# A row-tile stream ahead of the edge counts of a three-layer graph network

**Profiler page.** One profiled execution on the slowest core, in us unless ns is written; L12 is line 12 of the kernel. 1 busy time (PEld: TensorE's weight loads), 2 busy tenths in 40 slices (PEclk: granted clock), 3 DMA queues, 4 the chain that ended last, 5 costly groups with the idle time before them and its releaser, 6 DMA issues.

```text
span 1558.9 us, 24504 instructions
## 1 busy us (share of the span) xinstructions
PE 1492.0 (96%) x8678; PEld 850.1 (55%) x8678; DVE 756.9 (49%) x1473; ACT 378.6 (24%) x628; POOL 31.0 (2%) x48
## 2 busy tenths in 40 slices
PE   1499999999999999999999999999999999999997
PEld 1344455555555555565656565656555555656564
DVE  7688866366456637934242424243423233332413
ACT  6787861211111122211212020202021111111110
POOL 2400000000000000000000000000000000000000
PEclk9799999999999999999999999999999999999998
DMA  6100001232224121211111111111210202020100
GB/s 206 44 13 13 25 13 48 80 115 68 85 75 127 57 64 39 69 55 41 48 41 47 40 47 40 47 40 47 57 31 27 66 8 73 0 73 16 30 16 16
DMA packets 97595, 79.92 MB, mean 51 GB/s; under 512 B 5158, under 2 KB 86004, under 8 KB 97536
## 3 DMA queue, kind: packets, MB, share of 16 engines
q1 hardware_dynamic: 88560, 71.47, 15.0%
q10 hardware_dynamic: 8976, 7.68, 1.6%
HBM read 74.79 MB, written 3.84 MB: 50 GB/s over the span
## 4 chain that ended last, share of the span: by engine, by line
PE 95%; DVE 3%; ACT 1%; issue 1%; DMA 0%; SPq 0%; POOL 0%; DVEq 0%; ACTq 0%
PE trio L1574 24%; PE pair L1548 24%; PE trio L1423 13%; PE trio L1492 12%; PE trio L1566 8%; PE trio L1445 5%; PE trio L1392 3%; PE pair L1402 2%; PE trio L1482 1%; PE trio L1429 1%; DVE part L934 1%; PE trio L1607 1%; DVE tile_max L999 0%; ACT h_a L686 0%; ACT h_b L677 0%
## 5 line engine op out<-in xcount | busy, mean ns | idle before, releaser
L1574 PE MATMUL trio<-counts,late 128*128 (+4 forms) x2160 | 382.5, 339 | 0.0
L1574 PEld LDWEIGHTS trio<-counts,late 128*128 (+2 forms) x2160 | 211.2, 98 | 169.0
L1101 DVE SCALAR_TENSOR_TENSOR late<-pair,sc,late 128x384 f16<-128x384 f32 x120 | 74.2, 618 | 291.9 <-ACT late L796 289.8
L1548 PE MATMUL pair<-w_split,h_b 128*128 128x384 f16 (+1 forms) x1260 | 205.7, 326 | 0.0
L1423 PE MATMUL trio<-h_a,w_split 128*128 128x416 f16 x1134 | 204.3, 339 | 0.0
L1492 PE MATMUL trio<-counts,h_b 128*128 128x416 f16 (+3 forms) x1080 | 190.8, 339 | 0.0
L796 ACT ACTIVATE late<-pair,sc 128x384 f16<-128x384 f32 x120 | 69.8, 581 | 448.9 <-PE pair L1548 448.9
L1548 PE MATMUL pair<-w_split,h_a 128*128 128x384 f16 (+1 forms) x1080 | 176.5, 326 | 0.0
L1271 DVE SCALAR_TENSOR_TENSOR part<-trio,sc,inv 128x416 f32<-128x416 f32 (+1 forms) x108 | 70.4, 652 | 206.3 <-PE trio L1574 203.8
L1548 PEld LDWEIGHTS pair<-w_split,h_b 128*128 (+2 forms) x1260 | 126.6, 100 | 78.5
L1423 PEld LDWEIGHTS trio<-h_a,w_split 128*128 128x128 f16 x1134 | 109.4, 97 | 87.3
(11 more groups left out here) (191 smaller groups left out, 1066.9 us busy)
## 6 DMA issues: line engine op xcount, KB each, us to landing
w_split<-in_L_gnn_w_rel_dram SPq DMA_DIRECT2D x42, 448.0 KB, 3.8
late<-in_L_gnn_w_rel_dram SPq DMA_DIRECT2D x36, 256.0 KB, 3.2
w_split<-in_L_gnn_w_rel_dram SPq DMA_DIRECT2D x21, 384.0 KB, 3.0
late<-in_L_gnn_w_rel_dram SPq DMA_DIRECT2D x18, 384.0 KB, 3.1
late<-in_L_gnn_w_rel_dram SPq DMA_DIRECT2D x18, 192.0 KB, 2.8
h_b<-in_x_dram SPq DMA_DIRECT2D x6, 576.0 KB
out_dram<-h_b ACTq DMA_DIRECT2D x6, 576.0 KB
h_b<-in_L_gnn_w_root_dram SPq DMA_DIRECT2D x1, 3136.0 KB, 15.0
```

The costliest lines, as they stand in the source:

```text
L1101: V.scalar_tensor_tensor(out=lo, in0=pair[0:rows, bank, 0:RELS * P], scalar=c_(l, M_SCALE)[0:rows], in1=hi, op0=ALU.mult, op1=ALU.subtract ...
L1548: last = M.matmul(pair[0:rows, bank, 0:RELS * P], h_in[l][:, ph, k, bass.ds(j * P, rows)], w_split[:, k, pw, 0:RELS, :].rearrange("p m e - ...
L1574: last = M.matmul(trio[:, slot, c, 0:cw], msgs[pm][0:rows, bass.ds(j, 1), r * P:(r + 1) * P].rearrange("p j e -> p (j e)"), counts[0:rows, ...
```

**Timings so far.**

| what | us |
|---|---|
| median of 3 runs | 1561.53 (1561.33 to 1564.4) |
| profiled execution, its own time | 1560.65 |
| its span in the profile | 1558.9 |
| TensorE busy (share of the span) | 1492.0 (96%) |
| VectorE busy | 756.9 (49%) |
| ScalarE busy | 378.6 (24%) |
| GpSimd busy | 31.0 (2%) |
| mean granted TensorE clock | 0.991 |

**Reference program.**

```python
h = jnp.maximum(_layernorm(x, axis=-1), 0.0)
h = jnp.concatenate([h, node_emb[node_type]], axis=-1)
# for each of three layers:
xw = jnp.einsum('nd,rde->rne', h, w_rel)
count = segment_sum(onehot(edge_type), dst)
inv = jnp.where(count > 0, 1.0 / jnp.maximum(count, 1.0), 0.0)
msg = xw[edge_type, src] * inv[dst, edge_type][:, None]
h = relu(segment_sum(msg, dst) + h @ w_root + bias)
# at the end: x + h
```

**Patch.**

- `x` is loaded by the sync queue in four pieces (tiles 0 to 3, 4 to 6, 7 to 8, 9) behind the edges, with three semaphores; the root rows' load moves behind the code stores. `node_emb` comes also broadcast to all partitions, and its largest value is taken by VectorE itself.
- The statistics run in two parts (tiles 0 to 3, tiles 4 to 9), each with its own square root and Newton step.
- A row tile is normed, then turned in two halves of three transposes each, a half in one bank out of six. Twenty evictions and twenty low parts of 128 x 384 take the place of six times three chunks.
- Of the five zeroings three stand at ScalarE's start, one behind the keys, and the fifth is a VectorE memset at its start.
- GpSimd makes `hot_type`, `types_hot` and the high part of `h0n`; VectorE adds the codes' squares and fills their ones. The first join of maxima goes.
- The root weight's maximum is taken in seven pieces between the low parts, and the first four groups' one-hot rows before the last low parts.

```diff
+            sp.wait_ge(edges_in, 48)
+            sp.dma_start(x_sb[:, 0:X_FIRST, :], ...).then_inc(x_first_in, 16)
+            sp.dma_start(x_sb[:, X_FIRST:X_MID, :], ...).then_inc(x_mid_in, 16)
+            sp.dma_start(x_sb[:, X_MID:NODE_TILES - 1, :], ...).then_inc(x_in, 16)
...
-            sp.wait_ge(coded, 2)
+            sp.wait_ge(coded, 1)
...
+            sp.dma_start(root_rows..., w_root1...).then_inc(root_rows_in, 16)
...
+            pthen(pool.memset(hot_type[0:EMB_COLS], 0.0))
...
+            pthen(pool.memset(types_hot, 1.0))
...
+            join(1)
             for j in range(NODE_TILES):
+                pool.wait_ge(x_normed, j + 1)
+                pool.tensor_copy(h0n[0:rows, 0, j, :], x_sb[0:rows, j, :]).then_inc(h0n_hi, 1)
                 pool.wait_ge(h0n_hi, j + 1)
                 pool.tensor_tensor(h0n[0:rows, 1, j, :], x_sb[0:rows, j, :], h0n[0:rows, 0, j, :],
                                    ALU.subtract).then_inc(h0n_lo, 1)
...
+            def high_unit(u):
+                act.wait_ge(h0_ready, u + 1)
+                nc.scalar.activation(unit_part(u, 0), unit_sums(u), ACT.Copy).then_inc(h0_hi, 1)
...
+            roots_of(0)
+            for j in range(X_FIRST):
+                normed(j)
+                if j == 1:
+                    act.wait_ge(codes_in, 16 * CODES * PLACED)
+                for u in range(2 * j - 2, 2 * j):
+                    if u >= 0:
+                        high_unit(u)
+            for u in range(2 * X_FIRST - 2, 2 * X_FIRST):
+                high_unit(u)
+            roots_of(1)
             act.wait_ge(rows_kept, 1)
             source_rows(0, 0)
+            for j in range(X_FIRST, NODE_TILES):
+                normed(j)
+                if j > X_FIRST:
+                    for u in range(2 * j - 2, 2 * j):
+                        high_unit(u)
+            high_w0(0, own_fill(0, 0))
+            for u in range(UNITS - 2, UNITS):
+                high_unit(u)
+            high_w0(1, own_fill(0, 1))
...
+            for j in range(X_FIRST):
+                row_stats(j)
+            dve.wait_ge(squared, 1)
+            V.tensor_tensor(feats[:, 2, :], feats[:, 2, :], feats[:, 3, :], ALU.add)
+            variances(0)
+            V.memset(feats[:, 3, :], 1.0).then_inc(coded, 1)
...
+            low_unit(6)
+            low_unit(7)
+            dve.wait_ge(keys_kept, 4)
+            dve.wait_ge(root_rows_in, 16)
+            for k in range(ROW_TILES):
+                ins = root_max(k)
+                if k % 2 and k < 6:
+                    low_unit(7 + k)
+                    low_unit(8 + k)
+            then(ins)
+            joined(1, 0, tile_max[:, 0:ROW_TILES])
...
+            weight_scales_of(RELS)
+            low_unit(14)
+            low_unit(15)
+            for slot in range(RING):
+                hot_rows(slot, slot)
+            low_unit(16)
+            low_unit(17)
+            low_w0(0, own_fill(0, 0))
+            low_unit(18)
+            low_unit(19)
+            low_w0(1, own_fill(0, 1))
...
+            def turn_unit(u):
+                j, rows, k0 = unit_of(u)
+                pe.wait_ge(x_normed, j + 1)
+                if u >= UNIT_BANKS:
+                    pe.wait_ge(h0_lo, u - UNIT_BANKS + 1)
...
+            for u in range(2 * X_FIRST, UNITS):
+                turn_unit(u)
+            pe.wait_ge(h0_lo, UNITS)
```

More of the change, by code:

```diff
@@ L66 @@
 X_FIRST = 4
+X_MID = 7
+PARTS = ((0, X_FIRST), (X_FIRST, NODE_TILES))
+UNITS = 2 * NODE_TILES
+UNIT_K = IN_CH // P // 2
+UNIT_BANKS = 6
 ROUNDS = GROUPS // RING
@@ L144 @@
 START = (0, 0, 1)
-JOINS = 2 + 2 * RELS + 2 * LAST
+JOINS = 1 + 2 * RELS + 2 * LAST
 def degree_join(r):
-    return 3 + 2 * r
+    return 2 + 2 * r
 def weight_join(l, r=0):
-    return 4 + 2 * r if l == 0 else 1 + 2 * RELS + 2 * l
+    return 3 + 2 * r if l == 0 else 2 * RELS + 2 * l
 def top_join(l):
@@ L174, in group_of, with units_under @@
     return next(g for g in range(GROUPS) if step in steps_beside(g))
+def units_under(c):
+    return 2 * ((CHUNKS[c][0] + CHUNKS[c][1] - 1) // P + 1)
 def x_tiles_under(t):
@@ L317, in gnn_kernel @@
         RAW0 = ROW_TILES * P
+        emb_all = flat_w[:, 0:TYPES * TYPE_DIM]
         raw0 = [flat_w[:, b * RAW0:(b + 1) * RAW0] for b in range(2)]
@@ L391, in emb_bank, with unit_bank, unit_of, unit_sums @@
             return (trio[:, 1, 2] if o < T[0] else pair[:, o % 2])[0:EMB_COLS, 0:P]
+        def unit_bank(u):
+            return trio[:, u % UNIT_BANKS // 3, u % 3]
+        def unit_of(u):
+            j, half = divmod(u, 2)
+            rows = P if j < NODE_TILES - 1 else LAST_ROWS
+            return j, rows, UNIT_K * half
+        def unit_sums(u):
+            j, rows, k0 = unit_of(u)
+            return unit_bank(u)[:, 0:UNIT_K * P].rearrange("p (k n) -> p k n", k=UNIT_K)[:, :, 0:rows]
+        def unit_part(u, part_h):
+            j, rows, k0 = unit_of(u)
+            return h_a[:, part_h, k0:k0 + UNIT_K, j * P:j * P + rows]
         def batch_rows(b):
@@ L402, in batch_bank @@
             return pair[0:SUB, b % 2].rearrange("p (u c) -> p u c", u=SUBS)
-        edges_in, x_first_in, x_in, small_in = sem("edges_in"), sem("x_first_in"), sem("x_in"), sem("small_in")
+        edges_in, x_first_in, x_mid_in, x_in, small_in = sem("edges_in"), sem("x_first_in"), sem("x_mid_in"), sem("x_in"), sem("small_in")
+        zero_made, hot_made, typed, emb_all_in = sem("zero_made"), sem("hot_made"), sem("typed"), sem("emb_all_in")
         types_in, nodes_in, root_rows_in = sem("types_in"), sem("nodes_in"), sem("root_rows_in")
@@ L451, in _ @@
             sp.dma_start(emb, node_emb).then_inc(small_in, 16)
+            sp.dma_start(emb_all, node_emb.rearrange("a n -> (a n)").partition_broadcast(P)).then_inc(emb_all_in, 16)
             for l in range(LAYERS):
@@ L457, in _ @@
                              ).then_inc(types_in, 16)
-            sp.wait_ge(x_first_in, 16)
-            sp.dma_start(root_rows.rearrange("p (k e) -> p k e", k=ROW_TILES),
-                         w_root1.rearrange("(k p) e -> p k e", p=P)).then_inc(root_rows_in, 16)
+            sp.wait_ge(edges_in, 48)
+            sp.dma_start(x_sb[:, 0:X_FIRST, :],
+                         x[0:X_FIRST * P, :].rearrange("(j p) c -> p j c", p=P)).then_inc(x_first_in, 16)
+            sp.dma_start(x_sb[:, X_FIRST:X_MID, :],
+                         x[X_FIRST * P:X_MID * P, :].rearrange("(j p) c -> p j c", p=P)).then_inc(x_mid_in, 16)
+            sp.dma_start(x_sb[:, X_MID:NODE_TILES - 1, :],
+                         x[X_MID * P:FULL_ROWS, :].rearrange("(j p) c -> p j c", p=P)).then_inc(x_in, 16)
+            sp.dma_start(x_sb[0:LAST_ROWS, NODE_TILES - 1, :], x[FULL_ROWS:N, :]).then_inc(x_in, 16)
             sp.dma_start(type_n[:, 0:NODE_TILES - 1], node_type[0:FULL_ROWS].rearrange("(j p) -> p j", p=P),
@@ L472, in _ @@
                                  ).then_inc(codes_in, 16)
+            sp.dma_start(root_rows.rearrange("p (k e) -> p k e", k=ROW_TILES),
+                         w_root1.rearrange("(k p) e -> p k e", p=P)).then_inc(root_rows_in, 16)
             def fill_rows(q, l, m, kt):
@@ L571, in _ @@
             pool.memset(one, 1.0).then_inc(consts_made, 1)
-            pool.memset(zero, 0.0).then_inc(consts_made, 1)
             def join(n):
@@ L577, in join @@
                 pool.partition_all_reduce(over_all, local, P, RMAX).then_inc(max_over_all, 1)
[L579 to L584, removed]
             psteps = Steps(pool, pool_step)
@@ L604, in _ @@
                                is_sub.unsqueeze(2).broadcast_to([P, PATTERN_SUBS, P]), ALU.mult).then_inc(pattern_made, 1)
-            join(2)
+            pool.wait_ge(keys_kept, 4)
+            pool.wait_ge(types_in, 16 * 2 * TYPES)
+            pthen(pool.memset(hot_type[0:EMB_COLS], 0.0))
+            for n, at in enumerate((0, LO_ROW)):
+                pool.tensor_scalar(hot_type[at:at + TYPES], type_i[at:at + TYPES], part_id[at:at + TYPES], HOT,
+                                   ALU.is_equal, ALU.mult).then_inc(hot_made, 1)
+                pool.wait_ge(hot_made, n + 1)
+            pool.wait_ge(nodes_in, 32)
+            pthen(pool.memset(types_hot, 1.0))
+            for n in range(TYPES):
+                for at in range(n, P, LO_ROW):
+                    pool.tensor_scalar(types_hot[:, 0:NODE_TILES - 1, at], type_n[:, 0:NODE_TILES - 1], float(n), None,
+                                       ALU.is_equal)
+                    ins = pool.tensor_scalar(types_hot[0:LAST_ROWS, NODE_TILES - 1, at:at + 1],
+                                             type_n[0:LAST_ROWS, NODE_TILES - 1:NODE_TILES], float(n), None, ALU.is_equal)
+            ins.then_inc(typed, 1)
+            join(1)
             for j in range(NODE_TILES):
                 rows = P if j < NODE_TILES - 1 else LAST_ROWS
+                pool.wait_ge(x_normed, j + 1)
+                pool.tensor_copy(h0n[0:rows, 0, j, :], x_sb[0:rows, j, :]).then_inc(h0n_hi, 1)
```

(148 more changed lines are left out.)

**After the run.** About level: a run takes 0.27% more time than it did.

The changed kernel takes 1566.12 us (median of 14 runs, 1564.89 to 1566.62) against 1561.49 us before (median of 14 as well): a ratio of 1.0027, 95% interval 1.0019 to 1.0035. It is slower by about 4.6 us. Its profiled span is 1564.2 us, 5.3 us longer than before.

The account below looks back on a forecast made before the run. VectorE was taken to bound the path ahead of the groups: a start 8 to 9 us earlier, less 1.5 us given back to GpSimd's work, makes about minus 7.5 us, so 1554 us, range 1548 to 1560.

Parts of the forecast that it names:

- TensorE waits only before the first group, and the end moves with its start: From the first group on TensorE is nearly full (39.97 of 40 us), so only the path before 69.84 us counts.
- VectorE becomes the bound ahead of the groups, which start at 60 to 62 us: Before the groups, VectorE's remaining work after about 39 us sets their start, 8 to 9 us earlier than before.
- the sum: VectorE's work from near 39 us to the groups: low parts, root maximum, join and scales, one-hot rows, weight part; 21 us.
- GpSimd's h0n work gives back 1.5 us: GpSimd's copies and subtractions run some 30 us, reaching into the groups where VectorE is busy; 1.5 us taken off the gain.
- The strongest way to slower: One-hot rows slowed from 0.31 to 0.45 us over 30 groups, root maximum held 5 us: near 1565 us; slower 0.07.

**Why the prediction was wrong.**

The prediction was 1554 us (1548 to 1560), a gain of about 7.5; the kernel lost 4.6. The main cause is that GpSimd's `h0n` work, ten copies and ten subtractions that split layer 1's normed rows into two fp16 parts, fell into the groups (the 160 steps that count the edges) and held VectorE up there. With that work taken away from GpSimd and the order of the other engines kept, the kernel took 1550.88 us, 15.2 us less than the whole change.

- *TensorE waits only before the first group, and the end moves with its start.* Half right. After the groups both kernels need the same time to within 0.5 us. But the groups' own length was taken as fixed but for 1.5 us, and it grew from 151.3 to 166.7 us.
- *VectorE becomes the bound ahead of the groups, which start at 60 to 62 us.* Right: 60.14 us, and VectorE is busy 14.28 of 15 us from 45 to 60 us. But the sum hid errors that met, so the match is in part luck. Some 6.4 us were spent in waits beside GpSimd's two comparisons for `hot_type` (the one-hot node types): two small products of VectorE took 2.96 and 3.76 us, and 0.18 and 0.16 us when the comparisons were moved back to VectorE; the first six low parts (VectorE's share of the fp16 split of `h_a`) were done at 40.8 us and not near 39. Against that, for one, the eight one-hot rows ahead of the groups took 1.86 us and not 3.6.
- *GpSimd's h0n work gives back 1.5 us.* This step failed. It gave back about 15 us: without it the groups took 151.3 us again. I had priced GpSimd's work as a share of VectorE's slack. In the runs VectorE's operation waits until GpSimd's operation is over: nine additions took 1.5 us on average instead of 0.4, and nine groups passed at about 2.7 us each instead of 0.95.
- *The strongest way to slower: GpSimd slows the one-hot rows and additions, and the root weight's rows, now loaded later, cost 5 us, near 1565 us.* The first half is what happened, but I gave a slower time a chance of 7%. That the price is close to the measured 1566.12 us is in part luck. The slowdown was not 0.31 to 0.45 us for a one-hot row over 30 groups; it was 0.3 to 0.77, and 0.4 to 1.5 for an addition, over nine groups, and it cost some 15 us alone. The root weight's rows played no part worth naming: their maxima begin at 43.1 us, right behind VectorE's earlier work.

The kernel before had the same ten GpSimd subtractions, and they did little harm, since they ran from 51.70 to 69.64 us, just ahead of its first group at 69.84. Its timeline, GpSimd and then VectorE:

```profile
51.70 9.65 POOL L611 TENSOR_TENSOR h_b<-late,h_b 128x768 f16<-128x768 f32 x6 [7.00 <-ACT h_b L677]
62.39 7.25 POOL L611 TENSOR_TENSOR h_b<-late,h_b 128x768 f16<-128x768 f32 x4 [1.03 <-ACT h_b L677]
...
48.99 1.59 DVE L1012 SCALAR_TENSOR_TENSOR h_a<-trio,h_a 128x512 f16<-128x512 f32 x3 [0.87 <-ACT h_a L686]
54.39 1.59 DVE L1012 SCALAR_TENSOR_TENSOR h_a<-trio,h_a 128x512 f16<-128x512 f32 x3 [1.93 <-ACT h_a L686]
67.79 2.40 DVE L1023 TENSOR_SCALAR inv<-inv 125x360 f16<-125x360 f16 x4 [4.46 <-ACT counts L643]
```

VectorE then did mostly low parts, with one operand in PSUM: three of them took 1.59 us with GpSimd idle at 49 us and 1.59 us with it busy at 54 us. Only its first one-hot rows met GpSimd's last subtraction: four took 2.40 us, and of these the first pair 1.95, where a pair takes about 0.5. That was the sign to read: as a mean of 445 ns over ten rows, against 308 over the whole kernel, it looks like a mild slowdown, and it was one long wait.

The change put the work into the groups in three ways. It added ten copies to GpSimd. The root weight's rows lie in `h0n`'s memory, and their maximum now ends at 52.9 us. And GpSimd's first subtraction then began only at 62.0 us. The groups meanwhile moved to 60.1 us.

The Trainium skill, "SBUF — State Buffer", section "Who interferes with whom", states the rule behind this: GpSimd shares a pair of SBUF ports with VectorE as an exclusive lock, whoever comes second waits the whole instruction out, and a VectorE instruction with two SBUF inputs collides only with a GpSimd instruction that reads SBUF, one in a 2-port mode (`tensor_scalar` can be in one) with any. The traces agree: additions took 1.5 us on average beside copies and subtractions, and 0.35 and 0.48 us beside memsets, in a run where GpSimd wrote zeros instead; one-hot rows were held by both. That the one-hot rows ran in a 2-port mode no trace here shows.

What remains of the change is worth something: without the h0n work the groups start 9.5 us earlier and the whole span is 9.9 us shorter than before. Where h0n would best be made was not tried.

**What to carry to other kernels.**

Before work is moved to GpSimd because GpSimd is idle, see what VectorE does in that stretch. Here operations with one operand in PSUM passed beside it, while additions and products of two SBUF operands (beside GpSimd's copies, subtractions and comparisons) and the one-hot rows (fp16 comparisons, beside memsets too) waited for it, an instruction at a time. Price such an overlap by the lengths of GpSimd's instructions (here a copy of 0.9 and a subtraction of 1.7 us set the pace of a group that otherwise takes 0.95), not as a share of slack. When a stage is pulled forward, check which off-path work used to end just before it and now falls inside it.

**What the hardware showed beyond that.**

GpSimd's first `tensor_tensor` behind a partition all-reduce (which takes a maximum over all partitions) started late in every trace that has one. After the change the all-reduce ran at 53.19 us, the copy right behind it at 53.45, and then nothing until the subtraction. The timeline of GpSimd after:

```profile
53.19 0.37 POOL L620 PARTITION_ALL_REDUCE few<-few  x1 [18.12 <-DVE few L1060]
53.45 0.89 POOL L665 CAST h_b<-late 128x768 f16<-128x768 f32 x1
62.00 1.63 POOL L667 TENSOR_TENSOR h_b<-late,h_b 128x768 f16<-128x768 f32 x1 [7.66 <-issue]
```

The gap was 7.66 us here, 7.05 with `hot_type` on VectorE, and 8.68 and 7.00 us behind two all-reduces of the kernel before; in the last of these the profile puts the wait down to ScalarE's copy, which ended at 47.67 us, so that 4 us of it are without a visible reason. With memsets in the place of copies and subtractions there was none: the twenty ran from 53.63 us on. In the changed kernel the gap pushed nineteen of the twenty h0n operations to 62 us and later. What makes the gap was not tested.
